# The order of a DMA queue: the lane load behind the preceding item's store and Y loads

## What was changed

The last part of `blocks_out`, which waits for the stored blocks and issues the lane load of item it+2, becomes a function of its own, and the slot calls it behind `inverses_in` of item it+1. `inverses_in` waits for the chain of item it+1 on GpSimd, stores XL, waits for that store and issues four loads into Y.

```diff
                         sp.dma_start(a_dram[r][q].rearrange("u j i -> j u i"), a_units(it)[pp, :, pp])\
                             .then_inc(l_st.sem, 16)
+
+                def lanes_in(it):
+                    if not it.live:
+                        return
+                    r = it.s % 2
                     wait(sp, l_inv, it.at(-1), 0)
                     seen()
                     wait(sp, l_st, it, 16 * NQ)
...
                     blocks_out(it.at(2))
                     inverses_in(it.at(1))
+                    lanes_in(it.at(2))
                     if it.s == 0:
                         weights_o(it.n)
```

## The computation

```python
state = state * g_t[..., None, None]
kv_mem = jnp.einsum('bhk,bhkv->bhv', k_t, state)
delta = b_t[..., None] * (v_t - kv_mem)
state = state + jnp.einsum('bhk,bhv->bhkv', k_t, delta)
o_t = jnp.einsum('bhk,bhkv->bhv', q_t, state)
```

## Where the time went without the edit

| | |
|---|---|
| Time, median of 3 runs | 2565.44 us (2556.67 to 2581.96) |
| Profiled execution: time, span | 2559.11 us, 2557.4 us |
| TensorE busy | 2253.8 us (88%) |
| VectorE busy | 1406.9 us (55%) |
| ScalarE busy | 1374.2 us (54%) |
| GpSimd busy | 1301.0 us (51%) |
| GpSimd idle until lanes land (tmpL from AL) | 565.4 us |
| VectorE idle until Y's blocks land (L1103) | 400.0 us |
| TensorE idle until VectorE's transposes (L527) | 120.7 us |
| SyncE waits for the matrices of AB (L1014) | 1067.6 us, 64 times |
| SyncE waits for the store of XL | 543.5 us, 64 times |

### Profiler output for the unedited kernel

One profiled execution on the slowest core, in us unless ns is written; L12 is line 12 of the kernel. 1 busy time (PEld: TensorE's weight loads), 2 busy tenths in 40 slices (PEclk: granted clock), 3 DMA queues, 4 the chain that ended last, 5 costly groups with the idle time before them and its releaser, 6 DMA issues. The chain is left out here.

```text
span 2557.4 us, 43413 instructions
## 1 busy us (share of the span) xinstructions
PE 2253.8 (88%) x13764; PEld 1734.6 (68%) x13764; DVE 1406.9 (55%) x2557; ACT 1374.2 (54%) x3307; POOL 1301.0 (51%) x4298
## 2 busy tenths in 40 slices
PE   2569999999999999999999999999999999976863
PEld 1257777777777777777777777777777777764543
DVE  5445566665555666665656555666555566544101
ACT  3446656565566566666656566656655666531110
POOL 1175555566555555566665555555665555522002
PEclk8678899888888999998999888998888999997977
DMA  1222212221222222221222221222221221121023
GB/s 38 87 52 51 57 44 55 48 50 49 52 55 53 48 55 54 49 56 46 60 47 58 49 59 44 54 49 53 49 50 52 55 55 43 41 73 59 30 92 103
DMA packets 267379, 138.87 MB, mean 54 GB/s; under 512 B 214832, under 2 KB 233232, under 8 KB 267024
## 3 DMA queue, kind: packets, MB, share of 16 engines
q1 hardware_dynamic: 248208, 98.34, 15.7%
q10 hardware_dynamic: 17408, 33.56, 5.3%
q0 software_dynamic: 1536, 4.20, 0.5%
HBM read 110.62 MB, written 25.43 MB: 53 GB/s over the span
## 5 line engine op out<-in xcount | busy, mean ns | idle before, releaser
L1220 POOL TENSOR_TENSOR tmpL<-AL,XL 128x60 f32<-128x60 f32 (+24 forms) x1984 | 566.9, 286 | 715.9 <-DMA AL<-a_blocks 565.4
L1224 POOL TENSOR_TENSOR XL<-XL,tmpL 128x60 f32<-128x60 f32 (+24 forms) x1984 | 571.6, 288 | 155.4
L1019 DVE SCALAR_TENSOR_TENSOR cbuf<-bank,ckq,cbuf 128x510 f32<-128x510 f32 (+2 forms) x384 | 286.7, 747 | 97.1 <-ACT cbuf L769 87.8
L1103 DVE STREAM_TRANSPOSE X<-Y 32x256 f32<-32x256 f32 x192 | 83.3, 434 | 404.0 <-DMA Y<-x_blocks 400.0
L1019 DVE SCALAR_TENSOR_TENSOR cbuf<-bank,cv,cbuf 128x510 f32<-128x510 f32 (+2 forms) x384 | 286.3, 746 | 14.1 <-ACT cbuf L796 3.0
L527 PE MATMUL bank<-X,AB 128*128 128x64 f32 x1024 | 183.1, 339 | 120.7 <-DVE X L1103 119.9
L527 PEld LDWEIGHTS bank<-X,AB 128*128 128x128 f32 x1024 | 169.5, 251 | 126.2 <-DVE X L1103 126.2
L620 PE MATMUL bank<-wo,zs 128*128 128x256 f32 x1024 | 245.7, 383 | 1.1 <-DVE zs L1076 0.9
L1014 DVE TENSOR_TENSOR AB<-E,bank 128x1024 f32<-128x1024 f32 (+1 forms) x256 | 231.8, 947 | 6.0 <-PE bank L517 3.7
L769 ACT ACTIVATE cbuf<-bank,ckq 128x512 f32<-128x512 f32 x128 | 88.0, 687 | 271.1 <-PE bank L421 259.6
L421 PE MATMUL bank<-xnT,wkq 128*128 128x512 f16 x768 | 190.4, 385 | 14.6 <-DVE cbuf L1019 12.5
(11 more groups left out here) (183 smaller groups left out, 4535.9 us busy)
## 6 DMA issues: line engine op xcount, KB each, us to landing
GB<-g_rows ACTq DMA_DIRECT2D x64, 512.0 KB, 4.9
AL<-a_blocks SPq DMA_DIRECT2D x64, 512.0 KB
a_blocks<-AB SPq DMA_DIRECT2D x256, 32.0 KB, 1.7
x_blocks<-XL SPq DMA_DIRECT2D x64, 128.0 KB, 9.1
Y<-x_blocks SPq DMA_DIRECT2D x256, 32.0 KB, 1.9
AB<-in_W SPq DMA_DIRECT2D x12, 352.0 KB, 3.7
wst<-in_Wkq SPq DMA_DIRECT2D x16, 256.0 KB, 2.7
wst<-in_Wv SPq DMA_DIRECT2D x16, 256.0 KB, 2.6
```

The source lines that it names most:

```text
L1019: ins = v_.scalar_tensor_tensor(out=c, in0=ps[:, :, 0:S - d], scalar=taps[:, 3 - d:4 - d], in1=c, op0=ALU.mult, op1=ALU.add)
L1220: g_.tensor_tensor(t, a_blk[:, j, j + 1:BLK].unsqueeze(1).to_broadcast([P, k, m]), XL[:, r, 0:k, j].unsqueeze(2).to_broadcast([P, k, m]), ...
L1224: ins = g_.tensor_tensor(o, o, t, ALU.subtract)
```

## On the chip

New time over old: 1.0963, so slower.

Over ten runs of each, the changed kernel takes 2811.5 us (2803.99 to 2824.57) and the kernel before 2563.9 us; the ratio is 1.0963, 95% interval 1.0936 to 1.099. The spans of the two profiled executions are 2807.7 and 2557.4 us. Everything happens in the slots: the 63 intervals between the first and the last lane load grow from 33.57 us to (2474.3 - 103.5) / 63 = 37.63 us, and 63 x 4.06 = 256 us is the whole difference, less 5 us at the two ends.

What follows compares the result with a forecast made beforehand. The slot rate was taken as the bound: lane load 9.48, chain 22.3, store 2.6, Y issue 1.8 and releases 0.3 us make 36.5 against 33.6 us; 63 intervals add 183 us, giving 2745 us, between 2640 and 2800 us.

Steps and rivals of the forecast that it cites:

- one loop would set the slot: In the slots: lane load, chain, store, Y issue and releases form one loop, 36.5 us against 33.6 us.
- TensorE's stop of 1.26 us at the start of an item: TensorE's wait for transposed blocks: goes away as Y loads start some 7 us sooner; the saving is hidden under the loop.
- The chain, 22.3 us: Loop term on GpSimd: the 31 column steps, from 1020.11 to 1042.44, take 22.3 us.
- the store, 2.6 us: Loop term: the store of the inverses, without the lanes' company, estimated at 2.6 us instead of 9.03 us.
- the Y issue with releases, 2.1 us: Loop terms: issue of four Y loads 1.8 us, and releases between the terms 0.3 us.
- the lane load's term: Loop term: lane load from issue to the first GpSimd product, 9.48 us, read from the kernel before.
- The way to the other side: Lanes alone land in 5.5 us, loop 32.5 us, kernel about 2500 us; chance of faster by over 1%: 0.09.

## Looking back

### Why the direction was right and the size too small

**The main cause.** The lane load of an item was put behind the store of the preceding item's inverses, and that store needs the chain on GpSimd which the preceding lane load feeds. So lane load (10.78 us), chain (22.39), release (0.10), store until the Y loads go (2.37) and Y loads until the next lane load goes (2.01) became one closed loop of 37.65 us, where a slot took 33.6 us before. 63 slots make 256 us of it; 248 us were measured. Shown by cuts: with five of 31 chain steps left out, the changed kernel's slot fell to 34.17 us and its time to 1.0281 times the kernel before (two runs; 1.103 uncut), while the same cut in the kernel before moved nothing (1.0028, interval 0.9987 to 1.007). And with the lane load waiting for the chain but issued ahead of the store and the Y loads, the kernel took only 1.0115 times the time before: the wait alone fits, the store's landing and the Y issue in the loop don't. Of the 10% about 7 are the loop as such, and about 3 that the lane load got longer in it: with the loads beside it moved away, the changed kernel still took 1.0699 times the time before.

**That one loop would set the slot** was forecast, and held: what was cut from the chain or taken from the lane load came back in every slot, and in 52 slots in the middle the next lane load left 4.28 to 6.13 us behind the end of a chain, 4.48 us on average, with nothing but the store and the Y issue in between.

**That TensorE's stop of 1.26 us at the start of an item would go away.** The Y loads do follow their store 2.37 us later, not 9.21 us. But this step of the forecast was written as a saving that the loop hides, and in truth there was none: TensorE waits for the loop, 5.97 us in one slot in the middle, and 312.9 us in all at that line where it had been 120.7 us. This is the page after:

```profile
L533 PE MATMUL bank<-X,AB 128*128 128x64 f32 x1024 | 186.0, 342 | 312.9 <-DVE X L1109 312.9
```

**The chain, 22.3 us, the store, 2.6 us, and the Y issue with releases, 2.1 us,** measured 22.39, 2.37 and 2.11 us. The 2.6 us were an estimate that no row gave. The store had taken 9.03 us because it went behind the lanes; that was read rightly, since with the lane load issued ahead of it again the store took 8.88 us.

**The step that failed is the lane load's term.** The forecast carried its 9.48 us over from the kernel before, as if its company there, the XL store right behind it, were an upper bound. The loop turned it into 10.78 us, 1.3 us longer; the other terms came to 0.13 us less than forecast, so the loop was 37.65 us instead of the 36.48 us that the forecast's terms add up to. 63 x 1.17 = 74 us, of which 5 us go off again at the two ends of the kernel. By 66 us the measured 2811.5 us pass the forecast of 2745 us. This term carried the time over the upper end of 2800 us. The lane load lost one neighbour and found others, because the whole cycle shifted. In three of the four items of a pass the 512 KB load of the gates on ScalarE's queue is issued some 6 us behind it (1048.71 against 1042.48), where it had been issued 18 us behind it (1028.84 against 1010.63). And in three of the four a weight load is issued 0.7 us behind it on its own queue, where it had been issued after the lanes had landed (1055.94 against 1053.51). These are the two lines before:

```profile
1028.84 0.37 ACTq L757 DMA_DIRECT2D GB<-g_rows  x1
1055.94 0.37 SPq L327 DMA_DIRECT2D wst<-in_Wz  x1
```

With the gate load issued later, the lane load took 9.77 us on average; it fell by 0.9 to 1.3 us for the three items that had had that load beside it, and not for the fourth. With most weight loads moved too, it took 9.28 us, where it had been 10.64 us in the changed kernel on the same chip, and the kernel came down from 2793.8 to 2709.0 us. So the new neighbours account for all that it took beyond 9.48 us.

How much of the DMA engines the lane load uses, and what came beside it, is to be seen in the DMA view of the kernel before and of the changed kernel, in 40 slices of 0.3 us (the first digit row is the busy share of the 16 engines in tenths). Before, from 1044 us on:

```profile
DMA  0000000996122132123222522222221000001552
```

After, from 1042 us on:

```profile
DMA  5252407078985422222222222367656686864210
```

The 9s at the start of the first row are the XL store, the 7s to 9s at the start of the second a weight load. While the lane load is alone the share is 0.2 to 0.3, that is, about four of 16 engines are at work: half a megabyte goes through a quarter of them. The packet records of the traces say the same: a lane load is 128 packets of 4096 bytes, and about four of these are under way at a time. In the second row the 6s to 8s towards the end are the gate load beside the lanes. The Trainium skill, "DMA: Bandwidth & Descriptors", section "Why a DMA increments its semaphore by 16 and not by 1", says that a DMA is spread over the largest number of engines, 16 at most, that divides the slowest dimension of both sides. The lane load's slowest dimension is its four copies, so by that rule it has four engines; the trace agrees, with 0.2 to 0.3. The Trainium skill's page "DMA: Bandwidth & Descriptors", section "Queues, rings and completion order", says that each engine takes turns between the queues that have work for it. By that, the gate load on ScalarE's queue would take turns with the lanes on their engines. The runs agree in so far as moving it gave back 0.9 us of 10.64 us; the turns themselves no run here shows.

**The way to the other side** was that the 9.48 us are mostly sharing with the XL store and the lanes alone land in 5.5 us. They don't: with the XL store, the gate load and most weight loads out of their way they still took 9.28 us on average, and 9.02 to 9.27 us for the three items that had no gate load and no weight load beside them at all.

### What to carry to other kernels

Before moving a DMA behind another one in an in-order queue, write down what each of them waits for and look for a closed loop through a neighbouring engine. The sum of its terms is a floor under the period, however idle each engine in it looks: here GpSimd waited for lanes for a third of the slot, and was in the loop all the same. A wait that fits into the slot costs little, 1% here; what costs is each transfer's landing and each issue that the order puts into the loop behind the wait. And a transfer's time from the old trace is good only for its old company: when the cycle shifts, look up which transfers of the other queues fall beside it.

### What the runs showed of the hardware that was not expected

A load issued right behind another on the same queue delayed the one ahead of it. In the changed kernel with the gate load issued later, two of the four items of a pass had one weight load 0.7 us behind their lane load. When it was moved away their lane loads fell from 9.61 and 9.84 us to 9.27 and 9.12 us. A third item had two, 0.7 and 3.6 us behind; only the later one was moved, and its lane load fell from 10.47 to 9.71 us. For the one behind which no weight load had stood it fell by 0.12 us, from 9.14 to 9.02 us; the two runs are from different chips, and so much may be their difference. The Trainium skill's page "DMA: Bandwidth & Descriptors", section "Queues, rings and completion order", says that within one queue of an engine descriptors are consumed in order; being ahead in that order did not protect the lanes here.

The packet records narrow it down. With the gate and weight loads moved, a packet of a lane load took 0.20 us on average in the three items with no load behind. In the item that kept its weight load it took 0.27 us while six or more of the weight load's packets were under way beside it. About four lane packets were under way at a time in either case, so each became slower rather than fewer of them running at once. Where they met, at DRAM, in the write into SBUF or on the way, was not tried.
